# Wider warm-up products and another order of the first loads in a fused conditional layer and gated linear layer

## The edit

Nine warm-up products of float32, 128 columns, become nine of 512 columns in the rounded float32 type, into a bank that the mixing of tile 1 writes later; one more follows the last bias product. The two gathers of tile 0 are issued on two queues, SyncE's and ScalarE's. ScalarE issues the loads of x3 and x4 and of the assignments later in its program. The blocks B11, B12 and B22 are loaded behind tiles 5, 9 and 10 instead of 4, 8 and 9.

```diff
--- before.py
+++ after.py
@@ -16,6 +16,7 @@
 P = 128
 BANK = 512
 WARM_UP = 9
+WARM_BETWEEN = (0, 0, 0, 1)
 
 THRESHOLD = 0.01
 TEMPERATURE = 0.1
@@ -278,25 +279,32 @@
             source = ffn_w[rows * HC * P:(rows + 1) * HC * P, columns * BANK:(columns + 1) * BANK]
             eng.dma_start(w_raw[name][:, :, :], source.rearrange("(c p) o -> p c o", p=P)).then_inc(w_loaded[name], 16)
 
+        def subjects_at_places(engine, first, count):
+            _, values = nc.values_load_multi_w_load_instructions(
+                subj_i[0:1, first:first + count], engines=[engine], min_val=0, max_val=S - 1,
+                skip_runtime_bounds_check_because="subjects are indices of the table")
+            return values
+
+        def gather(eng, i, h, subject):
+            eng.dma_start(mix_w[h * C:(h + 1) * C, i, h * D:(h + 1) * D],
+                          cond_w[bass.ds(subject, 1), :, :].rearrange("a c d -> (a c) d")).then_inc(mix_w_loaded[i], 16)
+
         @block.sync
         def _(sp):
             def subjects_of(first, tiles):
-                _, values = nc.values_load_multi_w_load_instructions(
-                    subj_i[0:1, first * PER:(first + tiles) * PER], engines=[mybir.EngineType.SP], min_val=0, max_val=S - 1,
-                    skip_runtime_bounds_check_because="subjects are indices of the table")
+                values = subjects_at_places(mybir.EngineType.SP, first * PER, tiles * PER)
                 return {first + n: values[n * PER:(n + 1) * PER] for n in range(tiles)}
 
             def load_mix_w(i, of_tile):
                 for h, subject in enumerate(of_tile):
-                    sp.dma_start(mix_w[h * C:(h + 1) * C, i, h * D:(h + 1) * D],
-                                 cond_w[bass.ds(subject, 1), :, :].rearrange("a c d -> (a c) d")).then_inc(mix_w_loaded[i], 16)
+                    gather(sp, i, h, subject)
 
             sp.dma_start(subj_i[:, :], subjects[0, :].partition_broadcast(K)).then_inc(subj_loaded, 16)
             sp.dma_start(x_tile(0)[:, 0:T // 2], x_rows[0:P, 0:T // 2]).then_inc(first_x_loaded, 16)
             sp.wait_ge(subj_loaded, 16)
-            subjects_at = subjects_of(0, 2)
-            load_mix_w(0, subjects_at[0])
-            load_mix_w(1, subjects_at[1])
+
+            gather(sp, 0, 0, subjects_at_places(mybir.EngineType.SP, 0, 1)[0])
+            load_mix_w(1, subjects_of(1, 1)[1])
             for i in range(2, TILES):
                 if i % 2 == 0:
                     subjects_at = subjects_of(i, 2)
@@ -306,14 +314,14 @@
                 if i >= X_BY_ACT:
                     load_x(sp, i)
                 load_mix_w(i, subjects_at[i])
-                if i == 4:
+                if i == 5:
                     load_w(sp, "B11")
                 if i == 6:
                     sp.wait_ge(assign_ready, 1)
                     load_w(sp, "B21")
-                if i == 8:
+                if i == 9:
                     load_w(sp, "B12")
-                if i == 9:
+                if i == 10:
                     sp.wait_ge(bias_spread, 4)
                     load_w(sp, "B22")
 
@@ -601,18 +609,20 @@
                 part = slice(2 * h, 2 * h + 2)
                 act.activation(w_hi[name][:, part, :], w_raw[name][:, part, :], ACT.Copy).then_inc(w_rounded[name], 1)
 
+            act.wait_ge(subj_loaded, 16)
+            gather(act, 0, 1, subjects_at_places(mybir.EngineType.Activation, 1, 1)[0])
             bias_from_psum(0)
 
             load_x(act, 2)
             bias_from_psum(1)
-            load_x(act, 3)
             bias_from_psum(2)
             bias_from_psum(3)
-            load_x(act, 4)
+            load_x(act, 3)
             act.wait_ge(cent_loaded, 16)
             act.activation(cent_parts[:, :, 0, :], cent_raw.rearrange("p (c k) -> p c k", k=K), ACT.Copy).then_inc(cent_hi_ready, 1)
+            load_x(act, 4)
+            upper(0)
             act.dma_start(assign_i[:, :], assignments[0, :].partition_broadcast(K)).then_inc(assign_loaded, 16)
-            upper(0)
             upper(1)
             upper(2)
             upper(3)
@@ -1108,10 +1118,16 @@
                 product(p, s, bank_of(p, s)).then_inc(product_done, 1)
 
             pe.wait_ge(ones_ready, 2)
-            for _ in range(WARM_UP):
-                pe.matmul(ps_score[:, 0:P], ones_rows[:, :].bitcast(F32), ones_rows[:, :].bitcast(F32), start=True, stop=True)
+            def keep_busy(times):
+
+                for _ in range(times):
+                    pe.matmul(mix_banks[1][0][:, :], ones_rows[:, :], ones_rows[:, :].unsqueeze(1).to_broadcast([P, BANK // P, P]),
+                              start=True, stop=True)
+
+            keep_busy(WARM_UP)
             for q in range(4):
                 spread_bias(q)
+                keep_busy(WARM_BETWEEN[q])
             pe.wait_ge(mix_w_zeroed, PER)
             pe.wait_ge(mix_w_loaded[0], 16 * PER)
             pe.wait_ge(first_x_loaded, 16)
```

## The program it belongs to

```python
w = weights[subjects]; b = biases[subjects]
y = jnp.einsum('bct,bcd->bdt', x, w) + jnp.transpose(b, (0, 2, 1))
rows = y.reshape(-1, 1024)
dots = jax.nn.softmax(rows @ centroids.T / 0.1, axis=-1)
hits = dots > 0.01
query_sel = jnp.any(hits, axis=1)
row_sel = jnp.any(hits, axis=0)[assignments]
dense = rows @ weight.T + bias
out = jnp.where(query_sel[:, None] & row_sel[None, :], dense, 0)
return x + out.reshape(x.shape)
```

## The kernel as it stood

| what | value |
|---|---|
| time, median of 3 runs | 225.86 us (225.77 to 225.91) |
| the profiled execution | 226.49 us, its span 224.7 us |
| TensorE busy | 215.9 us (96%) |
| VectorE, ScalarE, GpSimd busy | 167.0, 65.8, 123.9 us |
| granted clock of TensorE, 8 to 10, 10 to 12, 12 to 14 us | 0.50, 0.66, 1.00 |
| DMA share and rate, 14 to 18 us | 1.05, 358 to 393 GB/s |
| DMA share and rate, 18 to 24 us | 0.74 then 0.60, 249 then 207 GB/s |
| DMA rate, 32 to 45 us | 367 to 393 GB/s |
| the load of the assignments | issued at 7.5 us, landed 7.1 us later |

### Its profile

The page is one execution under the profiler, slowest core; times in us unless marked ns, Lnnn a source line. Parts: engine busy times, 40 slices in busy tenths (PEclk is TensorE's granted clock), DMA queues, the critical chain, the costliest instruction groups (busy, mean ns, idle before and its releaser), DMA issues.

```text
span 224.7 us, 3195 instructions
## 1 busy us (share of the span) xinstructions
PE 215.9 (96%) x1164; PEld 185.9 (83%) x1164; DVE 167.0 (74%) x224; ACT 65.8 (29%) x100; POOL 123.9 (55%) x91
## 2 busy tenths in 40 slices
PE   8899996999999999999999999999999999999992
PEld 7789995898888988899878888888888888888882
DVE  7177999996658618894579599948997588569573
ACT  2434672650011016134236222222222222222100
POOL 1059435400000000408894999989998997997315
PEclk9799999999999999999999999999999999999998
DMA  5996999930000000000202101893357348126513
GB/s 180 332 303 204 369 327 389 363 117 0 0 0 1 3 0 0 0 22 28 93 3 88 52 0 47 283 322 146 141 198 265 95 136 280 56 81 228 198 56 140
DMA packets 17182, 31.15 MB, mean 139 GB/s; under 512 B 4176, under 2 KB 4432, under 8 KB 17168
## 3 DMA queue, kind: packets, MB, share of 16 engines
q1 hardware_dynamic: 15552, 27.28, 35.3%
q10 hardware_dynamic: 1616, 3.69, 4.8%
HBM read 22.57 MB, written 8.39 MB: 138 GB/s over the span
## 4 chain that ended last, share of the span: by engine, by line
PE 81%; DMA 5%; POOL 3%; DVE 3%; SPq 3%; issue 2%; POOLq 1%; ACT 0%; DVEq 0%
PE bank L1101 49%; PE bank L1086 19%; PE bank L1017 7%; PE ps_score_t L1036 4%; DMA mix_w<-cond_w_dram 4%; POOL one_hot_assign L494 2%; SPq L291 1%; DMA y_all<-x_dram 1%; DVE bias_rows L725 1%; POOL y_lo L437 1%; PE ps_score L1047 1%; SPq L274 1%; POOLq L109 1%; DVE y_all L733 1%; POOL y_all L557 1%
## 5 line engine op out<-in xcount | busy, mean ns | idle before, releaser
L437 POOL TENSOR_TENSOR y_lo<-y_all,y_hi 128x1024 fp32r<-128x1024 f32 x7 | 17.1, 2441 | 76.9 <-ACT y_hi L578 76.9
L461 POOL TENSOR_TENSOR y_lo<-y_all,y_hi 128x512 fp32r<-128x512 f32 x32 | 45.9, 1436 | 10.8 <-ACT y_hi L675 10.5
L675 ACT ACTIVATE y_hi<-y_all 128x512 fp32r<-128x512 f32 x32 | 20.2, 632 | 63.3 <-PE bank L1101 59.8
L1101 PE MATMUL bank<-t_hi,y_hi 128*128 128x512 f32 x96 | 37.5, 390 | 0.0
L1101 PE MATMUL bank<-t_lo,y_hi 128*128 128x512 f32 x96 | 37.3, 389 | 0.0
L1101 PE MATMUL bank<-t_hi,y_lo 128*128 128x512 f32 x96 | 37.3, 389 | 0.0
L1017 PE MATMUL bank<-mix_w,y_all 128*128 128x128 f32 x256 | 32.8, 286 | 3.2 <-DMA mix_w<-cond_w_dram 2.6
L1017 PEld LDWEIGHTS bank<-mix_w,y_all 128*128 128x128 f32 x256 | 31.5, 201 | 4.1 <-DMA mix_w<-cond_w_dram 2.9
L578 ACT ACTIVATE y_hi<-y_all 128x1024 fp32r<-128x1024 f32 x16 | 17.0, 1060 | 39.8 <-DVE y_all L733 21.8
L1101 PE MATMUL bank<-B_hi,y_hi 128*128 128x512 f32 (+1 forms) x72 | 27.8, 387 | 0.0
L1101 PE MATMUL bank<-B_lo,y_hi 128*128 128x512 f32 (+1 forms) x72 | 27.6, 384 | 0.0
(11 more groups left out here) (112 smaller groups left out, 380.9 us busy)
## 6 DMA issues: line engine op xcount, KB each, us to landing
out_dram<-y_all SPq DMA_DIRECT2D x25, 256.0 KB, 3.0
y_all<-x_dram SPq DMA_DIRECT2D x11, 512.0 KB, 10.0
y_all<-x_dram SPq DMA_DIRECT2D x19, 256.0 KB, 3.0
b_raw<-ffn_w_dram SPq DMA_DIRECT2D x4, 1024.0 KB, 8.0
y_all<-x_dram ACTq DMA_DIRECT2D x4, 512.0 KB, 4.7
more<-x_dram SPq DMA_DIRECT2D x7, 256.0 KB, 3.9
x_parked<-x_dram SPq DMA_DIRECT2D x4, 256.0 KB, 4.7
mix_w<-x_dram SPq DMA_DIRECT2D x3, 256.0 KB, 3.2
```

Source lines behind the costliest of these rows:

```text
L437: eng.tensor_tensor(y_lo[i // 2 % 2][:, k, :, :], y_all[:, i, :, :], y_hi[i // 2 % 2][:, k, :, :].bitcast(F32), ALU.subtract).then_inc(sig ...
L461: pool.tensor_tensor(lo, left_source(product), hi.bitcast(F32), ALU.subtract).then_inc(left_lo, 1)
L675: act.activation(left_parts(product)[0], left_source(product), ACT.Copy).then_inc(left_hi, 1)
L1101: mm = pe.matmul(bank[:, columns], a[:, c, :], b[:, c, columns], start=(c == 0 and m == 0), stop=(c == HC - 1 and m == 2))
```

## On the chip

Change in run time: +0.49%.

The changed kernel takes 227.21 us (median of 20 runs) against 226.03 us for the kernel before (20 runs): the ratio is 1.0049, 95% interval 1.003 to 1.0069. It is slower by about half a per cent, where a gain of 1% was forecast. Single executions of the changed kernel lie between 225.8 and 229.8 us, those of the kernel before between 225.1 and 230.2 us, so one profile is one case of each. The two profiled executions differ by as much as the medians: 227.89 us with a span of 226.1 us after, 226.49 us with a span of 224.7 us before. The ratios leave out the few executions that lie far above the fastest of their kernel; the medians and the ranges are over all.

What follows compares the result with a forecast made beforehand. TensorE, busy 215.9 of 224.7 us, was taken as the bound. Savings of 0.3 + 0.4 + 1.5 + 2.2 = 4.4 us at most became 2.8 us with the faster clock, 2.0 without: 223.4 us, 80% range 222.0 to 224.9.

Steps and rivals of the forecast that it cites:

- B21 and tiles 7 to 9 back by 0.5 to 1 us: Start of the kernel: assignments issued about 3 us later delay their one-hot, which B21 waits for; cost 0.5 to 1 us.
- the 2.2 us of the wait before tile 9: TensorE before tile 9: loading B12 behind tile 9 takes 1 MB out of its way, saving at most 2.2 us.
- The way to lose that the forecast named: Assignments land near 20 us, B21 and tile 7 come 3 us later, TensorE waits longer than it gained: 226.8 us.
- The clock: TensorE at tile 0: wider warm-up products and one more raise the clock by then, saving 1.5 us; six chances in ten.
- The first gathers: Tiles 0 and 2: one gather per queue starts tile 0 0.3 us sooner; tile 2's wait of 0.39 us goes.
- the scores of tiles 8 and 9 and their slack of 1.8 us: Scores starting at 47.72 us: VectorE's low part of tile 9 limits the gain to 1.8 us beyond VectorE's own about 1 us.

## Review

### Why the prediction was wrong

**The main cause.** The changed kernel is slower because ScalarE issues the load of the assignments only when the bias of tile 0 has been added, at 11.26 us instead of 7.47. They land at 18.6 us, GpSimd stands idle 3.92 us for them, and the low part of tile 2, which follows the one-hot of the assignments in GpSimd's program and which the scores of tiles 2 and 3 need, ends at 24.40 us. TensorE waits 2.29 us for it, then runs in part at half rate (tile 6 in 3.05 us for 1.95). That line alone, moved in the kernel before, made it 0.8% slower: 227.71 us, ratio 1.0082 (1.0044 to 1.0119). Put back in the changed kernel, it brought that from a ratio of 1.0049 to 1.0026 (0.9997 to 1.0056), 226.13 us; these two intervals overlap, so the size inside the changed kernel is known less well than the sign. For the sign, eight of the ten executions with the line put back lay under 226.3 us, and three of twenty of the changed kernel, though the two were taken at different times.

Three more traces with the late load have a wait at the same place: 1.77 us in the kernel before with that line moved, and 1.56 and 1.66 us in the changed kernel with the split of B11 moved (in the last it was VectorE's low part of tile 3, held up for 4.36 us beside the late GpSimd work). In none of the three did tile 6 slow down. So the wait belongs to the late load, while the 1.36 us of lower clock behind it belongs to the profiled execution. It mattered there: without it tile 8 would have started at 32.6 us and the first product of the weights near 39.8 (an estimate, with the 7.1 us between the two of that trace), no later than in the kernel before.

**The step that failed.** The forecast saw the late load and priced it as "B21 and tiles 7 to 9 back by 0.5 to 1 us", through SyncE only. It put the wait for the low part of tile 2 at nothing: it missed that GpSimd makes this part behind the same one-hot, and that it had been ready only 1.2 us before TensorE asked for it (22.23 against 23.42 us), while TensorE now came 1.3 us sooner (22.15 us, where the wait of 2.29 us begins). The cost was also larger: the one-hot ended at 21.52 us instead of 19.92, and up to tile 8 it was 2.29 us of waiting and, in that execution, 1.36 us of lower clock. The other term that failed is the 2.2 us of the wait before tile 9, of which nothing reached the end (see below). The way to lose that the forecast named, late assignments, B21 and tile 7 three microseconds later and a time of 226.8 us, came close to the measured 227.21 us, but that was luck in the path: in the changed kernel tile 7 did not wait at all, and its loads were only the next gate. When GpSimd made the low part of tile 2 ahead of the one-hot, the wait for it went, tile 7 waited 5.07 us, and the kernel took 231.71 us.

**The clock.** The forecast gave six chances in ten that the new warm-up saves 1.5 us on tile 0. In the changed kernel's trace it did: tiles 0 and 1 in 3.90 us instead of 5.44, and tile 4 1.37 us ahead. It does not in every execution: of six traces with the new warm-up four have tiles 0 and 1 in 3.81 to 3.90 us, one in 4.83 us, and one has the first three tiles in 6.79 us, where 5.8 would be the full rate. And it is no gain by itself. With the warm-up alone the kernel took 225.74 us, ratio 0.9993 (0.9969 to 1.0017), and in its trace tile 2 waited 1.39 us for its gathers.

**The first gathers.** Tile 0 was to start 0.3 us sooner and tile 2's wait of 0.39 us was to go. Tile 0 started at 7.80 us instead of 7.67, and tile 2 still waited 0.43 us. Neither came, though tile 2 had its data more than a microsecond sooner, by 12.1 us instead of 13.5.

**Tile 9.** The wait of 2.18 us before tile 9 did go, as forecast, and nothing reached the end. TensorE came to tile 9 2.2 us later than before, so the wait had only been filled. Behind it stood a second gate, 1.2 us away: the first product of the weights, D11, needs the low part of B11, which VectorE ends about 7 us after tile 8 starts, because it takes 3.42 us beside GpSimd's work on B21 instead of 1.21. In the kernel before it was ready at 38.75 us and D11 started at 39.91; in the changed kernel D11 stood 1.08 us until 0.10 us after it. So even without the late assignments the 2.2 us could have brought at most 1.2 as long as tile 8 starts no sooner. With the blocks alone moved the kernel took 225.95 us, ratio 0.9989 (0.9953 to 1.0026): the wait before tile 9 was gone and one of 1.20 us stood before D11. With that split put one VectorE instruction earlier in the changed kernel, where GpSimd rests, the wait before D11 went, and D11 started at 39.83 us; the time, 226.98 us, ratio 1.0041 (0.9995 to 1.0086), does not settle what that is worth. The forecast took its cap from the wrong place, the scores of tiles 8 and 9 and their slack of 1.8 us; no run stopped there.

**What held.** Everything up to D11 sets the end: span less start of D11 is 184.6 to 185.0 us in the kernel before, the changed one and the runs between them. The difference of the two spans, 1.4 us, is the 1.1 to 1.2 us by which D11 starts later, and 0.2 to 0.4 us behind it, of which 0.1 us lies in the first 24 products of the weights (5.57 us from D11 to tile 10 instead of 5.47) and the rest was not traced.

**What stays open.** Why the changed kernel with the assignments put back is not faster than before. The only profile of it is of its slowest execution, where tile 3's gathers, issued by 8.65 us, landed at 17.07. It suggests that an early load of the assignments takes transfer time from the gathers, which would be why the change gains at tile 2 and loses at the low part of tile 2. One slow execution does not show that, and one trace speaks against it as the only reason: the changed kernel with the split of B11 moved has the late load, and there tiles 2 and 3 waited 1.53 and 0.21 us for their gathers all the same. The gathers on two queues and the later loads of x3 and x4 were not run alone. The three parts that were (warm-up, blocks, assignments: 0.9993, 0.9989, 1.0082) multiply to 1.0064, and the whole change measured 1.0049, so the times ask for no large effect of what is left; their intervals of 0.2 to 0.4% would hide a small one.

### What to carry to other kernels

Before a load is issued later, follow each engine that consumes it in program order: what stands behind the consumer is delayed too, though it needs nothing of that load. Before a wait is taken away, look up when every other operand of the next two steps is ready; here the next gate stood 1.2 us behind a wait of 2.2. And with the first product of the main stage found (span less its start was the same within 0.4 us in every trace), a change of the start can be judged by that one time.

### What the runs showed of the hardware

- **VectorE and GpSimd hold each other up by whole instructions.** A split of 128x1024 on VectorE took 1.21 us alone and 3.37 to 3.42 us when GpSimd had started one of 2.4 us just before; in one run VectorE's low part of tile 3 took 4.36 us across two GpSimd instructions in a row. The other way round, GpSimd's one-hot took 3.82 us in the kernel before, started while VectorE made the low part of tile 1, and 2.84 us where VectorE started later than GpSimd. Moving the instruction never removed those 2.2 us where GpSimd was busy; it gave them to a neighbour (half of B21, the low part of tile 7, or the addition for tile 7).
- **The clock behind a wait.** TensorE's products ran wholly or in part at half rate behind waits of 2.29 us (3.05 us for tile 6, granted clock 0.50 from 26 to 28 us), 2.31 us (3.61 us for tile 3) and 5.07 us (3.79 us for tile 7). They kept the full rate behind the 2.18 us of the kernel before and behind 2.55 us in one run (2.02 us). Behind 2.55 us in another they did not (3.55 us). So a wait can be paid for twice, and two waits of the same length need not cost the same. The Trainium skill, "TensorE: Matmul & The Clock Gate", section "HAM oscillation — how this bites in real kernels", describes the clock falling in waits for transfers; here it also fell behind one for GpSimd.
- **The recorded clock and the rate can differ at the start.** With the blocks alone moved, the row of 12 to 14 us gives a granted clock of 1.00, yet TensorE, busy for all of it, ran 13 products of the mixing there, where at the full rate 16 take 1.95 us. The time per product is the safer reading.
